# A transformer layer on eight cores: feed-forward pieces in four strips, sines straight from the tanh, phase weights on SyncE's queue

## The chip, the cores and the metric
The kernel runs on the 8 cores of one Trainium2 chip, two dies of four cores. Each core has TensorE (PE, matmuls into PSUM), VectorE (DVE), ScalarE (ACT), GpSimd (POOL) and SyncE (SP), which here only issues DMAs. The metric is the device time of the slowest core, in microseconds (us).

## The reference
One layer over x of 2048 x 128: attention with 16 heads of 8, whose queries and keys have an amplitude and a phase, a layer norm, and a feed-forward network whose two inner matrices are butterflies of nine stages over 512.
```python
q_amp = softplus(x @ Wq_amp.T);  q_phi = pi * tanh(x @ Wq_phi.T)      # the same for k
q_amp = q_amp / sqrt(mean(q_amp**2, -1) + 1e-6)                         # per head
scores = (q_amp cos(q_phi) . k_amp cos(k_phi) + q_amp sin(q_phi) . k_amp sin(k_phi)) / sqrt(8)
scores = where(causal, scores * exp(log_scale)[head], -inf)
x1 = layernorm(x + softmax(scores) @ v @ Wo.T)
h  = gelu(butterfly(x1 @ W_exp + b_exp, up) + up_bias)
out = layernorm(x1 + butterfly(h, down) @ W_con + b_con + down_bias)
```

## The kernel before
Core r takes queries r, r+8, ...: 256 queries against all 2048 keys, each tile of 128 keys with those queries that may see it. The 2304 columns (256 queries, 2048 keys) are cut into five units of 512 (the last has 256). Nothing schedules the work but the order in which each engine's code is written, and semaphores.

**Front.** For each unit PE projects x to amplitudes and to phases (`project`, L398); the weights for the amplitudes are loaded by ACT at the top, those for the phases (`w_sb[:, 2:4]`, L676) by ACT behind x of unit 0, the scales of the heads (`q_scale`, `scale_sb`, L677 and L678) behind these. DVE bounds the amplitudes (L899), ACT takes exp and log, DVE adds and squares; PE sums the squares by head (L408), ACT turns the sums into reciprocal roots (`rms`, L715), PE spreads them (`spread`, L415). ACT takes the tanh of the phases (L695), the absolute value comes from ACT for unit 0 (L700) and from DVE for the others (L916), and ACT takes cosine and sine (L708, L709). DVE normalises the amplitudes (L926, L927), multiplies them into cosine and sine (`turn`, L940) and splits the result into two float16 parts (`split_hi` L944, `split_lo` L948). DMAs place the parts into `kq`: SP (L369), but POOL for the queries of unit 0 (`place_queries`, L806). For the keys of a unit SP issues four copies once the high part is there and two more once the low part is.

**Slots.** Attention runs in 42 slots, numbered n. A slot is one tile of keys for some of the 16 heads: score matmuls (L510, on 64 rows each), two small ones for the mask (L516), an exp by ACT (L732) and value matmuls (L543), whose weights are the 9 columns of one head and whose sums go to the strip of 32 PSUM partitions of that head. In slot n PE issues the scores of n, the values of n - 2, and then what the table `STEPS` puts there. Slot 8 is the first that needs the keys of unit 1 (it waits for `placed[1]`), slot 24 those of unit 2, slot 31 those of unit 4.

**Feed-forward beside it.** The butterflies become matrices. POOL multiplies out their low four stages (`lo_mat`, L335 and L338, ready as `lo_wide`, L819) and middle three (`mid_mat`, ready as `mid_wide`, L823), DVE does the upper two (`hi_stage`, L973 and L975). PE multiplies the pieces (L444 for the up matrix, L452 for the down matrix): 16 pieces of one matmul each, of 128 x 128 weights and 128 or 129 moving columns, in the slots that `STEPS` gives as (step, first slot, bank). DVE takes the results out of PSUM in `feed_forward_beside(n)`, and the later units are turned and split in `units_beside(n)`, both in the order of n. Ahead of the slots PE runs `keep_warm` (L421), matmuls of zeros whose result nobody reads. Behind the slots come the closing chain of layer norms, GELU and the last products.

Of the kernel before, what the change touches and what calls it, by code (L numbers as in the profile page):

```python
# [67 lines left out]
STEPS = ((("up_lo", 0), 3, 0), (("up_lo", 1), 5, 1), (("up_mid", 0), 12, 0), (("up_mid", 1), 14, 1),  # L68
         (("down_mid",), 17, 0), (("down_lo",), 22, 1), (("up_turn",), 27, 0), (("o_turn", 0), 34, 0), (("attn_turn", 0), 37, 0), (("wo", 0), 39, 0))
# [57 lines left out]
def layer(nc, xT, xq, w_in, wo, log_scale, log_scale_rows, lead, lead_rows, max_lead, up_x, down_x, lo_coef, mid_coef, hi_coef,  # L127
# [24 lines left out]
    with ExitStack() as ctx:  # L152
# [223 lines left out]
        def _(pe):  # L376
# [55 lines left out]
            def step(s, i):  # L432
# [3 lines left out]
                if k in ("up_lo", "up_mid"):  # L436
# [7 lines left out]
                    ins = pe.matmul(m[:, i * (D + 1):(i + 1) * (D + 1)], wide[:, 0, 2 * s[1] + i, :], up_feat[:, 2 * s[1] + i, :], start=True, stop=True)  # L444
                elif k in ("down_mid", "down_lo"):
# [6 lines left out]
                    ins = pe.matmul(m[:, i * D:(i + 1) * D], wide[:, 1, i, :], down_feat[:, i, :], start=True, stop=True)  # L452
# [219 lines left out]
        def _(act):  # L672
            act.dma_start(w_sb[:, 0:2, :], w_in[:, 0:2, :]).then_inc(amp_w_loaded, 16)
            act.preload_act_table_set(TABLE_EXP_LN)
            act.wait_ge(x_loaded[0], 16)
# [20 lines left out]

            def absolute_phase(u):

                act.wait_ge(tanh_done, u + 1)
                act.activation(trig[:, 0, UNITS[u]], trig[:, 1, UNITS[u]], ACT.Abs).then_inc(phase_abs_by_scalar, 1)  # L700

            def sines(u):

                if u in ABS_BY_SCALAR:
                    act.wait_ge(phase_abs_by_scalar, ABS_BY_SCALAR.index(u) + 1)
                else:
                    act.wait_ge(phase_abs, ABS_BY_VECTOR.index(u) + 1)
                act.activation(trig[:, 0, UNITS[u]], trig[:, 0, UNITS[u]], ACT.Sin, scale=-math.pi, bias=half_pi[:, 0:1])  # L708
                act.activation(trig[:, 1, UNITS[u]], trig[:, 1, UNITS[u]], ACT.Sin, scale=math.pi).then_inc(trig_done, 1)  # L709
# [607 lines left out]
```

## Time and profile before
| | us |
|---|---|
| runs (median of 3) | 109.01 (108.66 to 109.12) |
| profiled execution, its own time | 108.88 |
| its span, slowest core (core 3) | 107.3 |
| busy: PE, ACT, DVE, POOL | 86.4, 60.1, 57.9, 33.9 |
| PE's wait for the phase weights | 5.8 |
| first score matmul, slot 8, first closing GELU table load | 44.06, 53.19, 89.68 |

All times in the rows are microseconds from the start of the span on core 3. A row in order of time gives the start, the length, engine, line, operation, out<-in and the shapes; what stands in brackets is the idle time before it and what ended it. A float32 matmul appears as two passes, so "x8" in a chain is four matmuls.

### The profile page before, as it was taken

What the parts mean: (1) busy time and instruction counts of PE and PEld (TensorE: products, weight loads), DVE (VectorE), ACT (ScalarE), POOL (GpSimd) and SP (SyncE); (2) the same over time, 40 slices, a digit from 0 to 9 for tenths busy, and PEclk for the clock granted to TensorE, in tenths of its full rate; (3) what the DMA queues carried; (4) which work ended last, traced back from release to release, by engine and by line L of the source; (5) the groups of instructions that cost most, each with busy time, mean ns of one, the idle gap of its engine ahead of it and who ended that gap; (6) DMA issues with size and microseconds to landing.
All of it is one profiled execution on the core that took longest, in us unless ns stands there. A gap on an engine that the chain in (4) does not pass through costs nothing.

```text
span 107.3 us, 3099 instructions; the slowest of 8 cores (103.9 to 107.3 us)
## 1 busy us (share of the span) xinstructions
PE 86.4 (81%) x1111; PEld 51.2 (48%) x1111; DVE 57.9 (54%) x113; ACT 60.1 (56%) x88; POOL 33.9 (32%) x72
## 2 busy tenths in 40 slices
PE   3994049999999999299999999999999599757500
PEld 2750035322849687134434545555576376536400
DVE  4327200988579987799888588111251015545410
ACT  4009700448997191397798686877875679213000
POOL 4000004888788959888600000000000002020220
PEclk9999955799999999999999999999999999998555
DMA  2979999871001513043377452000000000000110
GB/s 13 270 173 294 245 133 153 117 191 41 0 12 41 130 24 98 0 113 96 91 192 194 133 147 55 24 0 6 0 6 6 3 6 9 0 0 0 32 35 6
DMA packets 9236, 8.29 MB, mean 77 GB/s; under 512 B 1600, under 2 KB 8256, under 8 KB 9216
## 3 DMA queue, kind: packets, MB, share of 16 engines
q1 hardware_dynamic: 8512, 7.50, 30.7%
q10 hardware_dynamic: 576, 0.27, 1.0%
q0 software_dynamic: 128, 0.26, 0.9%
q8 instruction: 11, 0.18, 0.8%
q14 instruction: 9, 0.07, 0.2%
HBM read 3.18 MB, written 0.13 MB: 31 GB/s over the span
## 4 chain that ended last, share of the span: by engine, by line
PE 47%; POOL 18%; DMA 15%; issue 8%; DVE 3%; ACTq 2%; POOLq 1%; ACT 1%; DVEq 0%
PE ps_o L543 14%; PE ps_s L510 11%; DMA scale_sb<-log_scale 10%; PE ps_m L543 5%; POOL fly_b L335 4%; POOL lo_mat L338 4%; POOL fly_a L335 4%; DMA xT_sb<-xT 3%; PE ps_m L444 3%; PE ps_m L452 3%; POOL lo_wide L819 2%; PE ps_o L622 2%; DMA kq<-parts 2%; POOL kq L806 1%; ACTq L677 1%
## 5 line engine op out<-in xcount | busy, mean ns | idle before, releaser
L732 ACT ACTIVATE prob<-ps_s 128x1024 f32<-128x1024 f32 (+10 forms) x42 | 35.2, 861 | 13.9 <-PE ps_s L516 13.6
L875 POOL TENSOR_TENSOR rstd<-lnv,minus_half 128x1 f32<-128x1 f32 x4 | 2.2, 554 | 47.8 <-DVE lnv L1011 47.8
L510 PE MATMUL ps_s<-kq 64*128 64x256 f16 (+15 forms) x256 | 15.1, 222 | 2.5 <-DMA kq<-parts 1.3
L543 PE MATMUL ps_o<-prob,v_ext 128*9 128x256 f32 (+7 forms) x256 | 16.9, 335 | 0.0
L421 PE MATMUL ps_s<-zeros 128*128 128x256 bf16 x95 | 13.2, 298 | 1.9 <-DVE zeros L1205 1.9
L510 PEld LDWEIGHTS ps_s<-kq 64*128 64x128 f16 x256 | 6.6, 94 | 10.7 <-issue 8.5
L421 PEld LDWEIGHTS ps_s<-zeros 128*128 128x128 bf16 x95 | 9.9, 106 | 3.7 <-issue 1.8
L683 ACT ACTIVATE soft<-soft 128x512 f32<-128x512 f32 (+1 forms) x5 | 2.9, 581 | 12.4 <-DVE soft L899 12.4
L398 PE MATMUL ps_m<-xT_sb,w_sb 128*128 128x256 f32 (+1 forms) x6 | 3.9, 786 | 5.8 <-DMA w_sb<-w_in 5.8
L516 PE MATMUL ps_s<-mask_cols,mask_keys 64*128 64x32 f16 (+3 forms) x84 | 7.9, 183 | 0.0
L948 DVE TENSOR_TENSOR parts<-trig,parts 128x1024 f16<-128x1024 f32 (+1 forms) x5 | 6.5, 1306 | 0.4
L940 DVE TENSOR_TENSOR trig<-trig,amp 128x1024 f32<-128x1024 f32 (+1 forms) x5 | 5.8, 1169 | 1.5 <-DVE amp L927 1.0
L398 PE MATMUL ps_s<-xT_sb,w_sb 128*128 128x512 f32 (+1 forms) x12 | 6.5, 656 | 0.0
L543 PE MATMUL ps_m<-prob,v_ext 128*9 128x128 f32 (+7 forms) x256 | 6.4, 227 | 0.0
L543 PEld LDWEIGHTS ps_o<-prob,v_ext 128*9 128x9 f32 x256 | 4.3, 89 | 3.3 <-issue 0.4
L398 PEld LDWEIGHTS ps_m<-xT_sb,w_sb 128*128 128x128 f32 x6 | 1.9, 329 | 7.8 <-issue 7.6
L899 DVE TENSOR_SCALAR soft<-ps_s 128x512 f32<-128x512 f32 x4 | 2.8, 688 | 4.9 <-PE ps_s L398 4.9
L708 ACT ACTIVATE trig<-trig,half_pi 128x512 f32<-128x512 f32 (+1 forms) x5 | 3.4, 673 | 2.9 <-DVE trig L916 2.9
L794 POOL TENSOR_SCALAR over<-over 128x1 f32<-128x1 f32 x1 | 0.2, 250 | 14.7 <-DVE over L1217 14.7
L338 POOL TENSOR_TENSOR lo_mat<-fly_a,fly_b 128x64 f32<-128x64 f32 x8 | 4.4, 544 | 1.1
L543 PEld LDWEIGHTS ps_m<-prob,v_ext 128*9 128x9 f32 x256 | 3.9, 90 | 1.2 <-issue 0.6
L335 POOL TENSOR_TENSOR fly_b<-lo_mat,lo_sb 128x64 f32<-128x64 f32 x8 | 4.3, 539 | 0.0
(148 smaller groups left out, 149.2 us busy)
## 6 DMA issues: line engine op xcount, KB each, us to landing
kq<-parts SPq DMA_DIRECT2D x20, 128.0 KB, 2.5
kq<-zeros SPq DMA_DIRECT2D x2, 576.0 KB, 12.5
xT_sb<-xT SPq DMA_DIRECT2D x4, 256.0 KB, 5.7
kq<-parts SPq DMA_DIRECT2D x10, 64.0 KB, 2.0
lo_sb<-lo_coef SPq DMA_DIRECT2D x1, 512.0 KB, 8.3
up_feat<-up_x SPq DMA_DIRECT2D x1, 258.0 KB, 13.6
w_sb<-w_in ACTq DMA_DIRECT2D x2, 128.0 KB, 6.9
down_feat<-down_x SPq DMA_DIRECT2D x1, 256.0 KB, 9.1
```

The lines of the kernel that those rows point to most:

```text
L335: ins = eng.tensor_tensor(pairs(t), pairs(y)[:, :, i:i + 1, :].broadcast_to([P, nb * nf // (2 * stride), 2, stride]), w[:, :, first:first ...
L338: link(eng.tensor_tensor(y, ta, tb, ALU.add))
L398: ins = pe.matmul(bank[:, a:a + cols.stop - cols.start], w_sb[:, 2 * kind + is_key, :], xT_sb[:, cols], start=True, stop=True)
L421: pe.matmul(bank[:, 0:NQ], zeros[:, 0:P], zeros[:, 0:NQ], start=True, stop=True)
L444: ins = pe.matmul(m[:, i * (D + 1):(i + 1) * (D + 1)], wide[:, 0, 2 * s[1] + i, :], up_feat[:, 2 * s[1] + i, :], start=True, stop=True)
L510: ins = pe.matmul(ps_s[:, 2 * s + j, col:col + w], kq[of, g, NQ + kt * P:NQ + (kt + 1) * P], kq[of, g, EDGE * kt:NQ], start=(i == 0), stop ...
L516: ins = pe.matmul(edge, mask_keys[of, :], mask_cols[of, None, :].broadcast_to([HALF, sl.used, EDGE]), start=False, stop=True)
L543: ins = pe.matmul(of_sums, v_ext[:, kt, h, :], prob[:, sl.n % NPROB, at:at + sl.w], start=False, stop=final)
L708: act.activation(trig[:, 0, UNITS[u]], trig[:, 0, UNITS[u]], ACT.Sin, scale=-math.pi, bias=half_pi[:, 0:1])
L732: ins = act.activation(prob[:, sl.n % NPROB, 0:2 * sl.span].rearrange("p (b q) -> p b q", b=2), ps_s[:, 2 * s:2 * s + 2, 0:sl.span], ACT.E ...
L940: dve.tensor_tensor(trig[:, :, c], trig[:, :, c], amp[:, None, c].broadcast_to([P, 2, WIDTH[u]]), ALU.mult).then_inc(turned, 1)
L948: dve.tensor_tensor(parts[:, u, 1, :, 0:WIDTH[u]], trig[:, :, UNITS[u]], parts[:, u, 0, :, 0:WIDTH[u]], ALU.subtract).then_inc(parts_split, 1)
```

## The change
Four things, in one edit.
1. Each feed-forward piece (L444, L452) and the matmul of `wo` for the first half becomes four matmuls over 32 columns of the weights each, writing 32 partitions each (`by_strips`, new).
2. ACT writes the tanh to `soft` and the sine reads it there, as soon as the tanh is done; DVE takes all absolute values, and only the cosine waits for them. What `turn` waits for is the cosine.
3. The phase weights are issued by SP behind the third x. On ACT, `scale_sb` and then `q_scale` follow the table load at the top.
4. Order: pieces and the DVE steps that serve them move back in the slots, `hi_stage(1, ..)` for the first bit from the front into slot 4, and the turns and splits of units 2 to 4 to later slots; `scale_queries` ahead of softplus(4); POOL places the queries two low stages ahead of `lo_wide` instead of behind the first pair of mid stages; the last `keep_warm` has 24 matmuls instead of 48. The wait of the exps for `pv_done` goes; that for the scores is on the instruction itself.

```diff
-STEPS = ((("up_lo", 0), 3, 0), (("up_lo", 1), 5, 1), (("up_mid", 0), 12, 0), (("up_mid", 1), 14, 1),
-         (("down_mid",), 17, 0), (("down_lo",), 22, 1), (("up_turn",), 27, 0), (("o_turn", 0), 34, 0), (("attn_turn", 0), 37, 0), (("wo", 0), 39, 0))
+STEPS = ((("up_lo", 0), 5, 0), (("up_lo", 1), 7, 1), (("up_mid", 0), 14, 0), (("up_mid", 1), 16, 1),
+         (("down_mid",), 19, 0), (("down_lo",), 25, 1), (("up_turn",), 29, 0), (("o_turn", 0), 34, 0), (("attn_turn", 0), 37, 0), (("wo", 0), 39, 0))
...
                 sp.dma_start(xT_sb[:, UNITS[u]], xT[:, UNITS[u]]).then_inc(x_loaded[u], 16)
+                if u == 2:
+                    sp.dma_start(w_sb[:, 2:4, :], w_in[:, 2:4, :]).then_inc(phi_w_loaded, 16)
...
+            def by_strips(out_, weights, data, start=True, stop=True):
+                for j in range(P // STRIP):
+                    of = slice(STRIP * j, STRIP * (j + 1))
+                    ins = pe.matmul(out_[of, :], weights[:, of], data, start=start, stop=stop)
+                return ins
...
-                    ins = pe.matmul(m[:, i * D:(i + 1) * D], wide[:, 1, i, :], down_feat[:, i, :], start=True, stop=True)
+                    ins = by_strips(m[:, i * D:(i + 1) * D], wide[:, 1, i, :], down_feat[:, i, :])
...
-                keep_warm(4 * WARM, ps_s[:, 0, :])
+                keep_warm(2 * WARM, ps_s[:, 0, :])
...
-            act.wait_ge(x_loaded[0], 16)
-            act.dma_start(w_sb[:, 2:4, :], w_in[:, 2:4, :]).then_inc(phi_w_loaded, 16)
+            act.dma_start(scale_sb[:, :], log_scale.broadcast_to([P, H])).then_inc(scale_loaded, 16)
             act.dma_start(q_scale[:, :], log_scale_rows).then_inc(scale_loaded, 16)
-            act.dma_start(scale_sb[:, :], log_scale.broadcast_to([P, H])).then_inc(scale_loaded, 16)
...
+            def sine(u):
+                act.wait_ge(tanh_done, u + 1)
+                act.activation(trig[:, 1, UNITS[u]], soft[:, UNITS[u]], ACT.Sin, scale=math.pi)
+            def cosine(u):
+                act.wait_ge(phase_abs, u + 1)
+                act.activation(trig[:, 0, UNITS[u]], trig[:, 0, UNITS[u]], ACT.Sin, scale=-math.pi, bias=half_pi[:, 0:1]).then_inc(cos_done, 1)
...
-                    if sl.n >= NPROB:
-                        act.wait_ge(pv_done, sl.n - NPROB + 1)
...
                     lo_stage(d, i)
+                if i == LO - 2:
+                    place_queries()
...
-                elif n == 12:
+                elif n == 22:
                     turn(4)
+                elif n == 24:
                     split_hi(4)
                     split_lo(4)
```

On PE, from the values of slot 1 (behind the scores of slot 3) to the values of slot 4, before: the first pieces (`lo_wide`) stand there, one full-width matmul behind each slot's values.
```order
L543 MATMUL ps_o<-prob,v_ext 9x256 x4
L444 MATMUL ps_m<-up_feat,lo_wide 128x129
L510 MATMUL ps_s<-kq 128x240 x4
L516 MATMUL ps_s<-mask_cols,mask_keys 128x2x16 x2
L543 MATMUL ps_o<-prob,v_ext 9x256 x4
L444 MATMUL ps_m<-up_feat,lo_wide 128x129
L510 MATMUL ps_s<-kq 128x240 x4
L516 MATMUL ps_s<-mask_cols,mask_keys 128x2x16 x2
L543 MATMUL ps_o<-prob,v_ext 9x256 x4
L444 MATMUL ps_m<-up_feat,lo_wide 128x129
```

The same stretch of PE in the changed kernel, from the values of slot 1 to the piece behind the values of slot 3.
```order
L551 MATMUL ps_o<-prob,v_ext 9x256 x4
L518 MATMUL ps_s<-kq 128x240 x4
L524 MATMUL ps_s<-mask_cols,mask_keys 128x2x16 x2
L551 MATMUL ps_o<-prob,v_ext 9x256 x4
L518 MATMUL ps_s<-kq 128x240 x4
L524 MATMUL ps_s<-mask_cols,mask_keys 128x2x16 x2
L551 MATMUL ps_o<-prob,v_ext 9x256 x4
L428 MATMUL ps_m<-up_feat,lo_wide 32x129 x4
```

The pieces of slots 3 and 4 are gone from here, and the first one, behind the values of slot 3, is four matmuls of 32 columns; slots 5 to 8 carry the four `lo_wide` pieces now.

On ACT, from the tanh of unit 0 on, before (`soft` and `trig` are in SBUF, the banks `ps_m`, `ps_o` hold projected phases; what an instruction waits for stands behind it).
```order
L695 ACTIVATE trig<-ps_m 128x512 [waits phi_made]
L700 ACTIVATE trig<-trig 128x512 [waits tanh_done]
L695 ACTIVATE trig<-ps_m 128x512 [waits phi_made]
L708 ACTIVATE trig<-trig,half_pi 128x512 [waits phase_abs_by_scalar]
L709 ACTIVATE trig<-trig 128x512
L695 ACTIVATE trig<-ps_o 128x512 [waits phi_made]
L708 ACTIVATE trig<-trig,half_pi 128x512 [waits phase_abs]
L709 ACTIVATE trig<-trig 128x512
```

ACT's same place in the changed kernel.
```order
L701 ACTIVATE soft<-ps_m 128x512 [waits phi_made]
L706 ACTIVATE trig<-soft 128x512 [waits tanh_done]
L701 ACTIVATE soft<-ps_m 128x512 [waits phi_made]
L711 ACTIVATE trig<-trig,half_pi 128x512 [waits phase_abs]
L706 ACTIVATE trig<-soft 128x512 [waits tanh_done]
L701 ACTIVATE soft<-ps_o 128x512 [waits phi_made]
L711 ACTIVATE trig<-trig,half_pi 128x512 [waits phase_abs]
L706 ACTIVATE trig<-soft 128x512 [waits tanh_done]
```

The absolute value of unit 0 is gone, the sine of a unit follows its tanh, and the cosine, now last, waits for DVE.

On DVE, from the down stage (L973) over the first normalisation (L926) to the split of unit 0 (L948), before.
```order
L973 TENSOR_TENSOR hi_a<-down_feat,hi_sb 128x512 [waits hi_loaded,ffn_loaded]
L973 TENSOR_TENSOR hi_b<-down_feat,hi_sb 128x512
L975 TENSOR_TENSOR down_feat<-hi_a,hi_b 128x512 [waits dve_chain]
L926 SCALAR_TENSOR_TENSOR amp<-ps_s,q_scale,amp 128x256 [waits down_hi_done,rms_spread]
L927 SCALAR_TENSOR_TENSOR amp<-ps_s,amp 128x256
L954 COPY v_ext<-ps_s 128x64x8 [waits normed,v_made]
L916 SCALAR_TENSOR_TENSOR trig<-trig 128x512 [waits tanh_done]
L940 TENSOR_TENSOR trig<-trig,amp 128x2x512 [waits trig_done]
L944 CAST parts<-trig 128x1024 [waits turned]
L916 SCALAR_TENSOR_TENSOR trig<-trig 128x512 [waits tanh_done]
L948 TENSOR_TENSOR parts<-trig,parts 128x1024 [waits parts_split]
```

DVE's same place in the changed kernel.
```order
L931 SCALAR_TENSOR_TENSOR amp<-ps_s,q_scale,amp 128x256 [waits rms_spread]
L932 SCALAR_TENSOR_TENSOR amp<-ps_s,amp 128x256
L921 SCALAR_TENSOR_TENSOR trig<-soft 128x512 [waits normed,tanh_done]
L959 COPY v_ext<-ps_s 128x64x8 [waits v_made]
L921 SCALAR_TENSOR_TENSOR trig<-soft 128x512 [waits tanh_done]
L945 TENSOR_TENSOR trig<-trig,amp 128x2x512 [waits cos_done]
L949 CAST parts<-trig 128x1024 [waits turned]
L921 SCALAR_TENSOR_TENSOR trig<-soft 128x512 [waits tanh_done]
L953 TENSOR_TENSOR parts<-trig,parts 128x1024 [waits parts_split]
```

The three operations of the down stage are gone from the front (they stand behind the split of unit 1 now), and the absolute value of unit 0 stands ahead of the first values.

## Rows read from the trace of the kernel before
**Rows 1.** The page: span, and the granted clock in 40 slices.
```profile
span 107.3 us, 3099 instructions; the slowest of 8 cores (103.9 to 107.3 us)
...
PEclk9999955799999999999999999999999999998555
```

**Rows 2.** Waits to 45 us (who <- whom: us in total, times, longest).
```profile
PE ps_m L398 <- DMA w_sb<-w_in: 5.8, 1, 5.8
...
DVE over L1217 <- DMA scale_sb<-log_scale: 5.7, 1, 5.7
```

**Rows 3.** ACT in order of time (start us, us, engine line op).
```profile
4.84 0.35 ACTq L676 DMA_DIRECT2D w_sb<-w_in  x1
5.22 1.40 ACTq L677 DMA_DIRECT2D q_scale<-log_scale_rows  x1
6.65 0.76 ACTq L678 DMA_DIRECT2D scale_sb<-log_scale  x1
...
23.95 0.69 ACT L715 ACTIVATE rinv<-ps_s,rms_eps 128x512 f32<-128x512 f32 x1 [1.44 <-PE ps_s L408]
...
27.84 0.60 ACT L695 ACTIVATE trig<-ps_m 128x512 f32<-128x512 f32 x1
```

**Rows 4.** DMA issues (copies, KB each, median us from issue to landing).
```profile
kq<-parts SPq DMA_DIRECT2D x20, 128.0 KB, 2.5
...
xT_sb<-xT SPq DMA_DIRECT2D x4, 256.0 KB, 5.7
...
mid_sb<-mid_coef SPq DMA_DIRECT2D x1, 192.0 KB, 11.0
...
q_scale<-log_scale_rows ACTq DMA_DIRECT2D x1, 0.5 KB, 8.5
...
scale_sb<-log_scale ACTq DMA_DIRECT2D x1, 8.0 KB, 10.3
```

**Rows 5.** The view of one tile, `w_sb`, over its three loads.
```profile
DMA to landing us min/median/max: 3.9/7.0/9.9
```

**Rows 6.** DVE in order of time.
```profile
18.80 0.69 DVE L899 TENSOR_SCALAR soft<-ps_s 128x512 f32<-128x512 f32 x1 [1.58 <-PE ps_s L398]
...
30.87 1.38 DVE L940 TENSOR_TENSOR trig<-trig,amp 128x1024 f32<-128x1024 f32 x1 [0.34 <-ACT trig L709]
...
33.70 2.07 DVE L948 TENSOR_TENSOR parts<-trig,parts 128x1024 f16<-128x1024 f32 x1
...
43.45 1.28 DVE L940 TENSOR_TENSOR trig<-trig,amp 128x1024 f32<-128x1024 f32 x1 [0.97 <-DVE amp L927]
```

**Rows 7.** Busy us by engine in a window, then granted clock, DMA share, GB/s.
```profile
13.00:14.00 1.00, 0.00 (x0) 0.00 (x0) 0.00 (x0) 0.00 (x0) 0.00 (x0) 0.64 1.14 159
```

**Rows 8.** The chain that ended last (start us, us, what).
```profile
48.12 0.42 PE ps_m L444 x2
...
77.46 0.36 PE ps_o L543 x8
...
78.58 0.55 PE ps_m L543 x16
...
79.50 0.31 PE ps_m L543 x32
```

**Rows 9.** PE in order of time.
```profile
37.38 4.86 PE L421 MATMUL ps_s<-zeros 128*128 128x256 bf16 x43
...
44.06 0.39 PE L510 MATMUL ps_s<-kq 64*128 64x256 f16 x4 [1.28 <-DMA kq<-parts]
...
53.19 0.36 PE L510 MATMUL ps_s<-kq 64*128 64x224 f16 x4
```

**Rows 10.** SP's copies of unit 1, in order of time.
```profile
45.60 3.92 SPq L369 DMA_DIRECT2D kq<-parts  x4
...
49.62 1.16 SPq L369 DMA_DIRECT2D kq<-parts  x2
```

**Rows 11.** POOL in order of time.
```profile
49.27 2.78 POOL L823 TENSOR_TENSOR mid_wide<-mid_mat,in 128x512 f32<-128x512 f32 x2
```

More of the change, by code:

```diff
@@ L443, in step @@
                     wide = lo_wide if k == "up_lo" else mid_wide
-                    ins = pe.matmul(m[:, i * (D + 1):(i + 1) * (D + 1)], wide[:, 0, 2 * s[1] + i, :], up_feat[:, 2 * s[1] + i, :], start=True, stop=True)
+                    ins = by_strips(m[:, i * (D + 1):(i + 1) * (D + 1)], wide[:, 0, 2 * s[1] + i, :], up_feat[:, 2 * s[1] + i, :])
                 elif k in ("down_mid", "down_lo"):
@@ L466, in step @@
                     pe.wait_ge(tail_loaded, 16 * 5)
-                    ins = pe.matmul(m[:, 0:D], attnT[:, s[1] * P:(s[1] + 1) * P], wo_sb[:, :], start=True, stop=True)
+                    ins = by_strips(m[:, 0:D], attnT[:, s[1] * P:(s[1] + 1) * P], wo_sb[:, :])
                 elif k == "x1_turn":
@@ L694, in tanh @@
                 act.wait_ge(phi_made, u + 1)
-                act.activation(trig[:, 1, UNITS[u]], phi_bank(u)[:, 0:WIDTH[u]], ACT.Tanh).then_inc(tanh_done, 1)
-            def absolute_phase(u):
+                act.activation(soft[:, UNITS[u]], phi_bank(u)[:, 0:WIDTH[u]], ACT.Tanh).then_inc(tanh_done, 1)
+            def sine(u):
                 act.wait_ge(tanh_done, u + 1)
[L700 to L709, printed above, removed]
+                act.activation(trig[:, 1, UNITS[u]], soft[:, UNITS[u]], ACT.Sin, scale=math.pi)
+            def cosine(u):
+                act.wait_ge(phase_abs, u + 1)
+                act.activation(trig[:, 0, UNITS[u]], trig[:, 0, UNITS[u]], ACT.Sin, scale=-math.pi, bias=half_pi[:, 0:1]).then_inc(cos_done, 1)
             def rms(g):
@@ L731, in exps @@
                     else:
-                        ins = act.activation(prob[:, sl.n % NPROB, 0:2 * sl.span].rearrange("p (b q) -> p b q", b=2), ps_s[:, 2 * s:2 * s + 2, 0:sl.span], ACT.Exp, scale=DOWN)
+                        ins = act.activation(prob[:, sl.n % NPROB, 0:2 * sl.span].rearrange("p (b q) -> p b q", b=2), ps_s[:, 2 * s:2 * s + 2, 0:sl.span], ACT.Exp, scale=DOWN).wait_op(scores_ready, sl.n + 1, "sem-ge")
                     ins.then_inc(exp_done, 1)
@@ L757, in _ @@
             tanh(0)
-            absolute_phase(0)
+            sine(0)
             tanh(1)
-            sines(0)
+            cosine(0)
+            sine(1)
             tanh(2)
-            sines(1)
+            cosine(1)
+            sine(2)
             tanh(3)
+            cosine(2)
             tanh(4)
-            for u in range(2, NU):
-                sines(u)
+            for u in (3, 4):
+                sine(u)
+                cosine(u)
             act.wait_ge(flag_ready, 1)
@@ L843, in _ @@
                     mid_stage(d, i)
-                if i == 0:
-                    place_queries()
             for d in (0, 1):
@@ L1243, in _ @@
             values(4)
-            normalise(1)
             for u in (0, 2):
                 values(u)
+            normalise(1)
             normalise(2)
```

50 lines of the change are left out of this document (26 added, 24 removed).

## The prediction
> **What bounds the kernel now.** I read the page first, then the waits of the first 45 us, the order of time of ScalarE (ACT), VectorE (DVE) and TensorE (PE) on the slowest core, core 3, and last the chain and the DMA queues. The page gives the span, 107.3 us, and the spread of the cores, 103.9 to 107.3 [rows 1]. The measured time of that execution, 108.88, lies 1.6 above its span, and the median of the runs, 109.01, is 0.1 above that.
>
> There are three stretches. In the first, up to the first score matmul at 44.06 [rows 9], two loads are waited for: PE stands 5.8 us before the first phase projection for the phase weights, and DVE 5.7 us for the scales [rows 2]. Both were issued on ACT's queue, at 4.84 and from 5.22 to 7.4 [rows 3]; the phase weights landed 9.9 us after their issue [rows 5], `q_scale` 8.5 and `scale_sb` 10.3 [rows 4]. DVE's `tensor_reduce` at L1217 can't start before 6.65 + 10.3 = 16.95; the bound of unit 3, behind it, starts only at 18.80, since PE's amplitudes(3) stands behind the phase projection that waited [rows 6]. In the second, from 44 to about 90, PE works without a gap: each slot is four score matmuls, four value matmuls and, in 17 slots, a piece of the feed-forward that takes 0.42 us of the chain [rows 8]. The third is the closing dependency chain, which the change touches nowhere but at wo.
>
> **Phase weights on SP, scales earlier.** SP issues 256 KB of x about every 0.45 us, and x lands 5.7 us after issue [rows 4]. The third x is issued near 1.95 and lands near 7.9; the phase weights, half its size, follow at about 2.4 and I take 8.5 to 9 for their landing. Before, they landed at 4.84 + 9.9 = 14.7 and ended a wait of 5.8 [rows 2], so PE's work ahead of them ends at about 9.1, and the wait goes. The x behind are later by half a load, near 10.2 for the fourth; amplitudes(3), over the fourth x, then ends near 11.5 instead of 18.7. What is late next is the scales: `scale_sb` is issued after the table load, at 2.8 instead of 6.65, and `q_scale` from about 3.6 to 5.0. With the latencies of the same loads before, 10.3 and 8.5 [rows 4], that is 13.1 and 12.1; but the bytes ahead of `scale_sb` are fewer now than at 6.65, and x, issued at that time, took 5.7, so I put it near 10.5 and take 12.1 for the later of the two (bounds 10.5 and 15). DVE's bound of unit 3 then starts at 12.3, against 18.80: **6.5 us earlier**.
>
> From there the same work as before follows. From bound(3) to the first `rms` activation it took 5.15 (18.80 to 23.95), and 3.9 more to the first tanh at 27.84 [rows 3, 6]. So rms starts at 17.5 and tanh(0) at 21.4.
>
> The trace also shows what the wait did to PE's clock: during the idle stretch the granted clock fell (mean 0.64 between 13 and 14 [rows 7]) and stood at 0.5, which is 1.2 GHz, for two slices of 2.7 us and part of a third [rows 1]. With the wait gone PE has no such stretch in the front; the half-speed projections are part of the 6.5 and not counted again.
>
> **Sines from the tanh.** ACT loses one `Abs` (L700), and DVE gets absolute_phase(0) (512 columns, as the bound at 0.69 [rows 6]) before values(1). ACT now alternates tanh, sine, tanh, cosine, so that cosine(0) ends about 2.4 after the start of tanh(0); DVE's absolute values and values(1) are through 2.85 after it. Turn(0) stood 3.03 behind tanh(0) before (30.87 against 27.84) [rows 3, 6]: gain 0.2, bounds -0.5 and 0.6. Between turn(0) and turn(1) DVE took 12.6 (30.87 to 43.45). In it split_lo(0) took 2.07, where turn(0), as large, took 1.38 [rows 6]; beside it GpSimd (POOL) widened `lo_wide`. The absolute values behind it were stretched as well, and one of them is now done earlier. After the change POOL stands there waiting for the very splits, as place_queries has moved ahead of the last lo stages. I take 1.3 off, bounds 0 and 1.5. Turn(1) then starts at 17.5 + 19.5 - 0.2 - 1.3 = 35.5 instead of 43.45, **8.0 earlier**. The first half of the down stage, three operations on half of turn(0)'s elements, some 2.1 us, sat in front of normalise(0), which waited for `rms` anyway; behind split_lo(1) it delays turn(2), 16 slots ahead of its use.
>
> **First scores.** PE runs without waiting from spread(1) on. Before, 48 idle matmuls began at 37.38 (43 of them on record, in 4.86 us [rows 9]), so they ended at 42.8; the 24 that are left save 2.7. With `rms` 6.4 earlier PE is free at 42.8 - 6.4 - 2.7 = 33.7. The query parts are placed by POOL right behind split_lo(0), at about 28.2, plus 1.1 of issue, 1.9 of landing and 0.6 until PE starts: 31.8. So the first score matmul comes at 33.7, 10.4 earlier than 44.06.
>
> **What takes over.** Slot 8 needs the keys of unit 1. Before, DVE began turn(1) at 43.45, SP issued the four copies of the high part from 45.60 and the last two from 49.62 to 50.78 [rows 10]; with 2.5 from issue to landing [rows 4] the last landed at 52.6, and slot 8 began at 53.19 [rows 9]. That margin of 0.6 is too small: DVE gains 8.0, PE 10.4 plus about 1 us before slot 8 (three pieces instead of four, and cheaper). PE reaches slot 8 at 33.7 + (53.19 - 44.06 - 1.0) = 41.8, but its keys land at 35.5 + 9.1 = 44.6, so PE waits near 2.8 and slot 8 starts at about 44.7, **8.5 earlier** than 53.19. The earlier start and the shorter warm-up are thus worth nothing beyond this point.
>
> **Pieces in strips.** A piece was one matmul of 128 columns of weights, 0.42 on the chain. Now it is four with 32 columns each, each writing its own 32 rows of PSUM, the form of the value matmuls. The nearest rows: four value matmuls of 144 columns take 0.36, and eight of 128 take 0.55 [rows 8], so a further round of four behind a first costs about 0.2. The piece is such a further round, straight behind the value matmuls. I take 0.21 (bounds: 0.17, and 0.36 for a round by itself). Behind slot 8 there are 13 pieces instead of 12: 12 x 0.42 = 5.0 becomes 13 x 0.21 = 2.7, and wo gives 0.2: **2.5 gained**, bounds 0.6 and 3.0.
>
> Against small matmuls stands the number of instructions, 8 passes for 2. The row of the smallest value matmuls has 32 passes in 0.31 us, 0.01 apiece [rows 8], so 8 of them issue in under 0.1 and don't set the piece. The Trainium skill (TensorEngine Tiling (Array Packing), Instruction Overhead) puts a fixed cost of about 60 cycles on each matmul; at 2.4 GHz and one after the other that would be 0.8 us for those 32 and, as an estimate from the page, 0.2 added to each piece, 0.41 in all and no gain. The row disagrees with it for matmuls in different strips, and I go by the row.
>
> **Covers further on.** POOL's `mid_wide` ended at 52.05 [rows 11] against a first mid piece four slots behind 53.19. After: placement done at 29.3, two lo stages 2.5, `lo_wide` 2.6, six mid stages about 11 beside a busy DVE, widening 2.8: 48.5 to 50, against slot 14 and its piece near 50.5. The keys of unit 4 are now split behind take_down(down_mid), near 61, placed near 65.5 and needed at slot 31, near 66. DVE has the down-mid sums taken near 60, needed near 60.6. All three hold by under 2 us; I charge nothing, and 1.5 in the range.
>
> **Sum.** 107.3 - 8.5 - 2.5 = 96.3. The cores lay 3.4 apart [rows 1]; with the longest DMA wait gone another may be the slowest, so I add 0.1, and 1.6 outside the span: **98.0 us**.
>
> **The rivals.**
> (a) The clock falls in the new wait before slot 8. The trace had it fall about 4 us after PE's last work at 9.1 [rows 7]; a wait of 2.8 may be too short or not. Then some 5 us of slots, about as long as the worked part of the low stretch before [rows 1], run at 1.2 GHz; what is array time in them doubles, most of 2.5: +2, 100.
> (b) The scales are no earlier, since loads on ACT's queue go last whatever their time of issue. For it: phase weights and scales took 8.5 to 10.3 where x took 5.7 [rows 4]. Against: `mid_sb`, issued on SP at 4.80, took 11.0 [rows 4]. DVE's bound(3) would then start at 17.3, 0.35 behind the landing and 1.5 earlier, split and slot 8 some 3 earlier, with the pieces 107.3 - 3 - 2.5 + 1.6 = 103.4.
> (c) The loads on ACT's queue take turns with SP's and land soon. The phase weights took 9.9 [rows 5], which speaks against; then bound(3) waits only for PE, 11.6, and the time is 0.7 less, 97.3. The Trainium skill (DMA: Bandwidth & Descriptors, Queues, rings and completion order) has each DMA engine go round robin between its queues; by that rule the scales would be in at once.
> (d) Slower than before: the four strips don't overlap and each costs what the full piece costs. A piece is 1.68; 13 x 1.68 - 5.0 = +16.8 behind slot 8, so 96.3 + 2.5 + 16.8 + 1.6 = 117. The change is a loss as soon as a piece costs over about 1.3. The rows of 0.55 for eight value matmuls [rows 8] speak clearly against it.
> (e) The strips do nothing for the time, as DVE or a key transfer binds at slots 14, 25 or 31 instead: the 2.5 shrinks to 1 or less, 99.5 to 100.5.
>
> **How the numbers follow.** The forecast with its own bounds has 0.60, (a) 0.12, (b) 0.09, (c) 0.08, (d) 0.03, (e) 0.08. The range 95.3 to 102.0 takes in the forecast's bounds (scales at 10.5 to 15, pieces at 0.17 to 0.36), (a), (c) and (e) and leaves out (b) and (d). Some 0.5% is what a measurement of this kernel can tell from no change; only (d) and mishaps beyond it lie on the other side: faster 0.95, same 0.01, slower 0.04.
>
> **What would show it.** PE's wait for `w_sb` gone and amplitudes(3) done before 12; DVE's reduce of the scales near 12; tanh(0) near 21.4; first score matmul at 33 to 34; a wait of 2 to 3 us of PE at slot 8 for `kq`, with the granted clock at 1.0 behind it; pieces at about 0.2 on the chain. The forecast is wrong if the scales still land near 17, if the clock falls at slot 8, or if new waits of PE for misc_free, mid_ready or unit 4 sum to over 1.5.

## The result, and the profile of the changed kernel

The changed kernel takes 101.79 us (median of 4 runs, 100.48 to 106.09) against 108.87 before; the ratio is 0.927, with a 95% interval of 0.919 to 0.934. The profiled execution took 101.3 us, its span on the slowest core, now core 6, is 99.7. So it is 7 to 8 us faster where the prediction had 11 (98.0), and inside its range of 95.3 to 102.0. That execution lies 3.3 above the forecast. In some executions of most kernels one die runs at a lower clock or the whole takes over 1.5% longer than the fastest; the ratios leave these out, the medians contain them, and the profiled executions of the runs "unit 4 in slot 17" and "48 and order" below are such, so the figures need not agree.

The page: span and granted clock, which answer to [rows 1]. The long low stretch of the front is gone, and a short one stands near 45 us, where there was none before.
```profile
span 99.7 us, 3179 instructions; the slowest of 8 cores (96.9 to 99.7 us)
...
PEclk9999999999999999995899999999999999985555
```

The front. ACT in order of time, then the DMA issues (copies, KB each, median us from issue to landing), then DVE; they answer to [rows 3, 4, 6].
```profile
1.50 1.28 ACT L682 ACT_TABLE_LOAD   x1 [1.50 <-PEq L1310]
1.54 0.42 ACTq L683 DMA_DIRECT2D scale_sb<-log_scale  x1
1.99 0.45 ACTq L684 DMA_DIRECT2D q_scale<-log_scale_rows  x1
...
17.63 0.69 ACT L717 ACTIVATE rinv<-ps_s,rms_eps 128x512 f32<-128x512 f32 x1 [1.55 <-PE ps_s L409]
...
21.51 0.60 ACT L701 ACTIVATE soft<-ps_m 128x512 f32<-128x512 f32 x1
```
```profile
w_sb<-w_in SPq DMA_DIRECT2D x1, 128.0 KB, 6.0
...
scale_sb<-log_scale ACTq DMA_DIRECT2D x1, 8.0 KB, 5.3
q_scale<-log_scale_rows ACTq DMA_DIRECT2D x1, 0.5 KB, 6.3
```
```profile
11.71 0.16 DVE L1227 TENSOR_REDUCE over<-scale_sb 128x1 f32<-128x16 f32 x1
12.34 0.69 DVE L904 TENSOR_SCALAR soft<-ps_s 128x512 f32<-128x512 f32 x1 [0.48 <-PE ps_s L399]
...
24.03 1.23 DVE L945 TENSOR_TENSOR trig<-trig,amp 128x1024 f32<-128x1024 f32 x1
...
26.57 1.22 DVE L953 TENSOR_TENSOR parts<-trig,parts 128x1024 f16<-128x1024 f32 x1
...
35.55 1.28 DVE L945 TENSOR_TENSOR trig<-trig,amp 128x1024 f32<-128x1024 f32 x1 [0.98 <-DVE amp L932]
```
Bound(3) stands at 12.34, rms at 17.63, tanh(0) at 21.51 and turn(1) at 35.55: all within 0.15 of the forecast on this core (over the eight cores bound(3) lies between 11.26 and 13.74, turn(1) between 34.77 and 36.74). But bound(3) did not wait for the scales: they were in by 1.99 + 6.3 = 8.3, and the reduce ran as soon as DVE came to it. It waited 0.48 for PE, whose amplitudes(3) had stood for the fourth x, as PE in order of time shows:
```profile
11.14 1.10 PE L399 MATMUL ps_s<-xT_sb,w_sb 128*128 128x512 f32 x2 [0.96 <-DMA xT_sb<-xT]
...
33.76 0.39 PE L518 MATMUL ps_s<-kq 64*128 64x256 f16 x4
...
41.48 0.40 PE L428 MATMUL ps_m<-up_feat,lo_wide 128*32 128x129 f32 x8
44.20 0.37 PE L518 MATMUL ps_s<-kq 64*128 64x224 f16 x4 [2.31 <-DMA kq<-parts]
...
69.93 0.36 PE L518 MATMUL ps_s<-kq 64*128 64x16 f16 x16 [1.85 <-DMA kq<-parts]
```
The first score at 33.76 and slot 8 at 44.20, behind a wait of 2.31 for the keys of unit 1, are the forecast's too (33.7 and 44.7). The last row, slot 31, is what it did not have: another 1.85 for the keys of unit 4.

The same core in windows of 2 us (busy us by engine PE, PEld, DVE, ACT and POOL, granted clock, DMA share, GB/s):
```profile
42.00:44.00 2.00, 0.00 (x0) 0.00 (x0) 1.72 (x4) 0.15 (x1) 1.71 (x4) 1.00 0.50 138
44.00:46.00 2.00, 1.80 (x28) 0.98 (x28) 1.90 (x3) 0.92 (x1) 1.86 (x3) 0.71 0.00 0
46.00:48.00 2.00, 2.00 (x26) 0.54 (x22) 1.62 (x4) 1.27 (x2) 1.73 (x2) 0.50 0.00 0
```
PE did nothing from 41.88 to 44.20, and within the next microsecond the granted clock fell to 0.5, that is 1.2 GHz. It did so on five of the eight cores, behind waits of 2.11 to 2.35; on cores 1, 3 and 7, with 2.03 to 2.13, it stayed at 1.00.

The chain that ended last, from the piece at 53.57 to slot 31 (start us, us, what). Before, it ran on PE throughout here ([rows 8] has pieces of it).
```profile
53.57 0.22 PE ps_m L428 x8
...
54.91 0.44 DVE up_feat L1116
55.44 0.70 DVE hi_a L978
56.13 0.62 DVE hi_b L978
...
60.19 0.70 DVE trig L945
...
61.05 0.70 DVE down_feat L1038
...
61.85 0.44 DVE parts L949
...
62.35 0.54 SPq L370
...
65.60 4.08 DMA kq<-parts
...
69.93 0.36 PE ps_s L518 x16
```
A piece in strips takes 0.22 in the chain, for 0.42 before. From 54.91 on the chain leaves PE: DVE takes up_mid out of PSUM, does both upper stages of up (L978, L980), then turn(4), the down-mid sums (L1038) and split(4), SP issues the copies, and the last of them lands at 69.7. PE's own work between, with eight of the 13 pieces, is hidden by this in this execution. DVE had itself waited for that piece of PE, as DVE in order of time shows:
```profile
54.91 0.43 DVE L1116 COPY up_feat<-ps_m 128x258 f32<-128x258 f32 x1 [1.53 <-PE ps_m L428]
```
This wait is 1.52 to 1.53 on all five cores whose clock fell and 0.18 to 0.88 on the three others. So what the low clock cost PE went on into DVE's chain and the keys of unit 4.

How long all cores took from slot 8 to slot 31 shows both effects at once, for this kernel and those of the next section (one profiled execution each, us):

| kernel | least | mean of the middle two | most |
|---|---|---|---|
| before | 23.84 | 23.85 | 24.21 |
| changed | 23.13 | 24.49 | 25.73 |
| changed, pieces full width | 24.27 | 25.70 | 27.10 |
| changed, unit 4 in slot 17 | 23.13 | 23.57 | 24.64 |
| changed, 48 idle matmuls | 22.69 | 23.21 | 23.93 |
| both of these | 22.86 | 23.82 | 25.64 |
| changed, again | 23.13 | 24.13 | 24.86 |
| changed, order on DVE | 21.80 | 23.19 | 24.58 |
| 48 and order | 21.68 | 21.68 | 21.91 |
| 48 and order, again | 21.67 | 21.85 | 22.59 |
| 48, order, full width | 24.26 | 24.27 | 24.27 |
| 48, order, keys of unit 1 earlier | 21.68 | 21.92 | 22.29 |
| before, loads only | 23.85 | 23.85 | 23.85 |
| before, strips only | 21.95 | 22.58 | 23.90 |

The forecast had 23.84 - 2.5 + 0.2 (for wo, which lies behind slot 31) = 21.54. Core 6, which the profile calls slowest, took 25.73.

### The profile page after: what moved, and what is told of

It reads as the page before. It is cut to its first block, busy times and chain, and to the rows that moved or that the text cites. A ratio compares the mean times of both kernels' runs of the same rounds, so it can differ in the third digit from the quotient of the medians.

```text
span 99.7 us, 3179 instructions; the slowest of 8 cores (96.9 to 99.7 us)
## 1 busy us (share of the span) xinstructions
PE 80.8 (81%) x1189; PEld 48.5 (49%) x1189; DVE 56.7 (57%) x114; ACT 59.8 (60%) x87; POOL 30.2 (30%) x72
## 4 chain that ended last, share of the span: by engine, by line
PE 44%; DVE 18%; DMA 15%; SPq 8%; issue 8%; DVEq 1%; ACT 1%; POOLq 1%; POOL 1%
DMA xT_sb<-xT 8%; PE ps_s L518 7%; DMA kq<-parts 7%; SPq L370 6%; PE ps_o L551 6%; PE ps_m L551 5%; PE ps_s L422 3%; PE ps_s L416 3%; DVE amp L932 2%; PE ps_s L433 2%; PE ps_s L399 2%; PE ps_s L627 2%; DVE trig L945 2%; PE ps_m L416 2%; PE ps_m L428 2%
## 5 line engine op out<-in xcount | busy, mean ns | idle before, releaser
L551 PE MATMUL ps_o<-prob,v_ext 128*9 128x256 f32 (+7 forms) x256 | 17.8, 349 | 0.0
L422 PE MATMUL ps_s<-zeros 128*128 128x256 bf16 x71 | 10.6, 308 | 1.9 <-DVE zeros L1215 1.9
L422 PEld LDWEIGHTS ps_s<-zeros 128*128 128x128 bf16 x71 | 7.6, 110 | 3.4 <-issue 1.8
L953 DVE TENSOR_TENSOR parts<-trig,parts 128x1024 f16<-128x1024 f32 (+1 forms) x5 | 5.6, 1117 | 0.4
L524 PEld LDWEIGHTS ps_s<-mask_cols,mask_keys 64*128 64x128 f16 x84 | 4.3, 97 | 0.1
L399 PEld LDWEIGHTS ps_s<-xT_sb,w_sb 128*128 128x128 f32 x12 | 2.6, 250 | 3.2 <-issue 2.8
L745 ACT ACTIVATE hidT<-ps_s,up_bias_sb 128x128 f32<-128x128 f32 x4 | 1.5, 367 | 4.5 <-PE ps_s L627 4.4
L334 POOL TENSOR_TENSOR fly_a<-mid_mat,mid_sb 128x32 f32<-128x32 f32 x6 | 3.7, 614 | 0.7
L811 POOL DMA_DIRECT2D kq<-parts x4 | 2.3, 586 | 4.7 <-DVE parts L949 4.4
L409 PE MATMUL ps_s<-soft,of_head 128*32 128x512 f32 (+1 forms) x10 | 3.0, 556 | 0.8 <-DVE soft L916 0.8
```

What stands on the lines that cost most here:

```text
L334: ins = eng.tensor_tensor(pairs(t), pairs(y)[:, :, i:i + 1, :].broadcast_to([P, nb * nf // (2 * stride), 2, stride]), w[:, :, first:first ...
L399: ins = pe.matmul(bank[:, a:a + cols.stop - cols.start], w_sb[:, 2 * kind + is_key, :], xT_sb[:, cols], start=True, stop=True)
L409: return pe.matmul(bank[at:at + STRIP, 0:n], of_head[:, 0, :], soft[:, UNITS[u]], start=True, stop=True)
L422: pe.matmul(bank[:, 0:NQ], zeros[:, 0:P], zeros[:, 0:NQ], start=True, stop=True)
L524: ins = pe.matmul(edge, mask_keys[of, :], mask_cols[of, None, :].broadcast_to([HALF, sl.used, EDGE]), start=False, stop=True)
L551: ins = pe.matmul(of_sums, v_ext[:, kt, h, :], prob[:, sl.n % NPROB, at:at + sl.w], start=False, stop=final)
```

## The experiments

Each was timed in five rounds beside the kernel before, on the chip that its group shared. The three groups ran on different chips, so the ratios of a group are compared with each other. The theory was that two losses stand behind slot 8: the fall of the clock after the wait, and DVE with the copies of unit 4. Its rival was that only one of them counts, or that the strips are worth less than their row.

**Strips undone.** Every piece and wo one matmul again.
```diff
-                for j in range(P // STRIP):
-                    of = slice(STRIP * j, STRIP * (j + 1))
-                    ins = pe.matmul(out_[of, :], weights[:, of], data, start=start, stop=stop)
-                return ins
+                return pe.matmul(out_, weights, data, start=start, stop=stop)
```


> The changed kernel with each feed-forward piece and wo again as one matmul of 128 columns. If the strips give what the step of the prediction says (13 pieces at 0.21 less each, wo 0.2), it is 2.5 slower than the changed kernel: 103.4. If the keys of unit 4 set the time of slot 31 whatever PE does, the later PE only fills its wait of 0.7 to 1.85 there, and the strips are worth 1.0 or less: 101.9 or under. If the larger number of small matmuls costs elsewhere (the stalls of 0.9 for issue late in the slots), less still.

Measured: 103.62, ratio 0.949 (0.935 to 0.962). By the ratio that is 103.3 (101.8 to 104.7), near the 103.4 that was expected if the strips give all they should; but the changed kernel did not run in this group, so the price of the strips can't be read from it. From slot 8 to slot 31 it takes 25.70 in the middle, for 24.49 and 24.13 in the two profiles of the changed kernel, so the strips saved 1.2 to 1.6 there and not 2.7. In the trace the wait at the first down_lo piece is gone on all cores and that at slot 31 on seven: the later PE fills them. The clock fell on seven cores, behind waits of 1.50 to 1.99 at slot 8.

**Unit 4 early.**
```diff
-                elif n == 22:
+                elif n == 17:
                     turn(4)
-                elif n == 24:
                     split_hi(4)
                     split_lo(4)
```


> The changed kernel with turn(4) and both splits of unit 4 in slot 17, where DVE stood idle for 1.5 us, instead of slots 22 and 24. If PE's wait at slot 31 (0.7 to 1.85 by core) is a loss of its own, it goes and the time falls by 1.2 to 99.7. If it only takes in what another bound holds back anyway (DVE's pieces now later by 0.3, PE waits at the first down_lo piece), it stays at 100.9.

Measured: 102.80, ratio 0.936 (0.926 to 0.947). The wait at slot 31 is gone on all eight cores. The changed kernel has 0.927 above and 0.937 below, on other chips, so no gain in time can be told. The traces say more. On core 7, the only one that kept its clock, PE now waits 1.23 at the first down_lo piece, and slot 8 to slot 31 takes 23.13, as in the changed kernel with the clock up (23.13 to 24.09). On the seven others, whose clock fell, it waits at most 0.34 there, and the stretch takes 23.4 to 24.6, for 24.3 to 25.7. **So the wait was in part a symptom**: DVE's chain up to take_down is longer by split(4), and what PE does not lose at slot 31 it can lose there.

**48 idle matmuls.**
```diff
-                keep_warm(2 * WARM, ps_s[:, 0, :])
+                keep_warm(4 * WARM, ps_s[:, 0, :])
```


> The changed kernel with 48 idle matmuls ahead of the slots again instead of 24. PE then gets to slot 8 some 2.7 us later, just when its keys land, and its wait of 2.0 to 2.3 there is gone or under 0.5. If the fall of the clock in that wait costs 1.3 us on the cores that show it, granted clock stays at 1.0 through 44 to 49 on all cores, slot 8 starts as before (43.4 to 45.1) and the time falls by 1.0 to 1.5, to 99.6. If the fall costs nothing since keys or DVE set the pace behind slot 8, it stays at 100.9; if PE's late start delays slot 8, it is slower by up to 0.7.

Measured: 100.11, ratio 0.926 (0.914 to 0.938). No core's clock falls, slot 8 stands at 43.7 to 46.7, and it waits at most 0.62. The spans are 96.2 to 99.1. PE now waits 0.47 to 1.40 for `down_feat` at the first down_lo piece on all cores (0 to 0.47 in the changed kernel): part of what the clock gave back DVE kept. The ratio is no lower than the 0.927 of the changed kernel and 0.011 below the 0.937, on other chips and with intervals that overlap; what the clock is worth in time is shown by the third group.

**Both.**

> Both of the two edits before: unit 4 early and 48 idle matmuls. If the two losses are independent, their gains add: 98.4. If the wait at slot 31 is only where the time of the low clock is caught up, the sum is no more than the larger of the two: 99.6.

Measured: 101.80, ratio 0.941 (0.933 to 0.950). The two gains don't add; the pair is slower than 48 alone in its median, though the intervals overlap. PE waits 0.98 to 2.45 at the first down_lo piece on all eight cores, and behind this wait the clock fell on cores 4 and 5 (waits of 2.29 and 2.20; these have the two longest stretches, 25.64 and 25.54) and not on cores 6 and 7 (2.45 and 2.36). PE in order of time on core 6, at the first down_lo piece:
```profile
62.91 0.42 PE L428 MATMUL ps_m<-down_feat,lo_wide 128*32 128x128 f32 x8 [2.45 <-DVE down_feat L1038]
```
That pointed to the cause: with the clock up DVE is busy from turn(1) to the take_down of down_mid with one gap of 0.96 on this core, and whatever is put ahead of that take_down is paid by PE. The next edit tests it.

**The changed kernel again**, as the measure of the second group.

> The changed kernel itself once more, beside the three below on one chip, as their measure. 100.5 to 101.5, with PE's wait of 2 to 2.4 at slot 8 for the keys on every core and the granted clock at 0.5 behind it on some cores; if the fall belonged to that one execution and not to the wait, no core shows it now.

Measured: 102.81, ratio 0.937 (0.929 to 0.945), which is 102.0 by the ratio and so above what was expected. The clock fell on seven of eight cores, behind waits of 2.15 to 2.64; core 3, with 2.47, kept it. So it belongs to the wait, though not to each one.

**Order on DVE.** With 48 idle matmuls, and:
```diff
-                elif n == 20:
-                    hi_stage(0, up_feat[:, :, :], 1, up_hi_done)
-                elif n == 21:
-                    link(dve.tensor_tensor(up_bias_sb[:, :], up_bias_sb[:, :], up_feat[:, :, D], ALU.add))
                 elif n == 23:
                     take_down(("down_mid",))
+                elif n == 24:
+                    hi_stage(0, up_feat[:, :, :], 1, up_hi_done)
+                elif n == 26:
+                    link(dve.tensor_tensor(up_bias_sb[:, :], up_bias_sb[:, :], up_feat[:, :, D], ALU.add))
```


> The kernel with 48 idle matmuls, and on DVE the second hi_stage of up (2.2 us) and the sum of biases (0.3) behind take_down of down_mid instead of ahead of it. If DVE, busy without a gap from turn(1) on, is what PE waits for at the first down_lo piece of slot 25 (0.5 to 1.4 us by core) and at slot 31 (0.2 to 0.4), both waits go and the time falls by 1.0 to 1.5 against the kernel with 48 alone, to 98.9. If PE sets the pace there and the waits only take in slack, it stays at 100.1; if up_turn in slot 29 now waits for the late hi_stage, it is slower.

Measured: 99.86, ratio 0.912 (0.905 to 0.920), against 0.937 for the changed kernel on this chip, with intervals apart. No core waits at the first down_lo piece or at slot 31, six of the eight need 21.68 us from slot 8 to slot 31, and the forecast's 21.54 is met to 0.14. The kernel with 48 alone did not run in this group, so what the order on DVE is worth by itself is read from the stretch, 21.68 for 23.21 in the middle, and not from the times.

**Loads alone, on the kernel before.**
```diff
+                if u == 2:
+                    sp.dma_start(w_sb[:, 2:4, :], w_in[:, 2:4, :]).then_inc(phi_w_loaded, 16)
...
-            act.wait_ge(x_loaded[0], 16)
-            act.dma_start(w_sb[:, 2:4, :], w_in[:, 2:4, :]).then_inc(phi_w_loaded, 16)
+            act.dma_start(scale_sb[:, :], log_scale.broadcast_to([P, H])).then_inc(scale_loaded, 16)
             act.dma_start(q_scale[:, :], log_scale_rows).then_inc(scale_loaded, 16)
-            act.dma_start(scale_sb[:, :], log_scale.broadcast_to([P, H])).then_inc(scale_loaded, 16)
```


> The kernel before with only the loads moved: phase weights on SP behind the third x, scale_sb and q_scale on ACT behind the table load. By the prediction's terms bound(3) moves from 18.8 to 12.3, the first score from 44.1 to 37.7, slot 8 from 53.2 to 46.8, and nothing behind it changes: 107.3 - 6.4 + 1.6 = 102.5. If the scales still land late (its rival b) slot 8 comes only 1.5 earlier and the time is 107.3. If the change is more than its loads in the front (sines, order), this is slower than the changed kernel by 1.5 to 2.

Measured: 106.21, ratio 0.957 (0.948 to 0.966), which is 104.2 for 108.9, where 102.5 was expected. DVE on core 6 in order of time, and PE's first score:
```profile
11.38 0.69 DVE L899 TENSOR_SCALAR soft<-ps_s 128x512 f32<-128x512 f32 x1
...
23.79 1.41 DVE L940 TENSOR_TENSOR trig<-trig,amp 128x1024 f32<-128x1024 f32 x1 [0.34 <-ACT trig L709]
...
26.64 1.34 DVE L948 TENSOR_TENSOR parts<-trig,parts 128x1024 f16<-128x1024 f32 x1
...
35.00 1.23 DVE L940 TENSOR_TENSOR trig<-trig,amp 128x1024 f32<-128x1024 f32 x1 [0.98 <-DVE amp L927]
```
```profile
37.85 0.39 PE L512 MATMUL ps_s<-kq 64*128 64x256 f16 x4 [2.16 <-DMA kq<-parts]
```
Bound(3) stands at 11.38, and the loads alone bring turn(1) to 35.0, where the whole change has 35.55. From turn(0) to turn(1) it is 11.2 here, where this core took 12.35 before, so the 1.3 that the prediction took off that stretch came with the loads and did not need the move of place_queries: split_lo(0) takes 1.34 for 2.07, as it now runs ahead of POOL's widening of `lo_wide` (at 29.03 on this core) and not beside it. What the move does give is the first score: on seven of the eight cores it waits 1.69 to 2.20 here for the queries that POOL places, a wait that the changed kernel has on one core (0.49). Slot 8 stands at 47.2 to 48.9, where 46.8 was expected. Behind that wait the clock fell on cores 0 and 6, where slot 8 comes 10.58 behind the first score and not 9.13 as on the others.

**Strips alone, on the kernel before.** The edit is that of the change to L444, L452 and wo.

> The kernel before with only the 12 pieces behind slot 8, the four ahead of it and wo in strips. By the prediction's price of 0.21 less for each, slot 8 comes up to 0.8 earlier (less if its keys hold it, whose margin is 0.6), and 12 x 0.21 + 0.2 go behind it: 2.7 to 3.3 less, 105.7 to 106.3. If DVE binds at the first down_lo piece (it waited there only 0.25 us for PE before), up to 1 us of that is given back as a wait of PE for down_feat: 106.7 to 107.3.

Measured: 106.90, ratio 0.982 (0.975 to 0.989). Core 3, PE in order of time:
```profile
66.29 0.43 PE L427 MATMUL ps_m<-down_feat,lo_wide 128*32 128x128 f32 x8 [1.11 <-DVE down_feat L1040]
```
All eight cores wait there, 0.28 to 1.11; before, one did, for 0.33. Core 3, the slowest, waits another 0.92 for DVE at a piece before. The strips are worth 2.0 us here (1.3 to 2.7 by the interval) where the first forecast had 2.7 to 3.3; the time is that of the rival, that DVE binds at the first down_lo piece.

**The third group** has the kernel with 48 and the later hi_stage as its measure.

> The kernel with 48 idle matmuls and the later hi_stage once more, as the measure of the three below on one chip: 99.0 to 99.9, no wait of PE for DVE at slot 25 or for keys at slot 31, granted clock 1.0 from 34 to 84 on every core.

Measured: 99.59, ratio 0.904 (0.893 to 0.915). The clock stays up through the slots. Three cores have 0.61 to 0.68 of wait at slot 31, where none was expected, so that margin is thin. Core 3, PE in order of time, slot 8 and slot 31:
```profile
46.85 0.36 PE L518 MATMUL ps_s<-kq 64*128 64x224 f16 x4
...
68.52 0.36 PE L518 MATMUL ps_s<-kq 64*128 64x16 f16 x16
```

> The same with 24 idle matmuls, so that only the order on DVE differs from the changed kernel. If the fall of the clock behind the wait at slot 8 costs array time of its own, 1.2 to 1.5 us on the cores that show it, this is slower than the kernel with 48 by 1.0 to 1.5. If the 24 extra idle matmuls did nothing and the later hi_stage gave the whole gain, the two are equal.

Measured: 101.83, ratio 0.926 (0.915 to 0.936), against 0.904. The trace is clearer than the intervals, which touch. Core 5, slots 8 and 10, are 3.28 apart here; on core 3 above it is 1.89 (46.85 to 48.74):
```profile
44.52 0.56 PE L518 MATMUL ps_s<-kq 64*128 64x224 f16 x4 [2.10 <-DMA kq<-parts]
...
47.80 0.37 PE L518 MATMUL ps_s<-kq 64*128 64x224 f16 x4
```
Four cores need 23.16 to 23.20 to slot 31, 1.5 more than 21.68, and none of the four waits there. The clock fell on six cores, behind waits of 2.10 to 2.67 at slot 8; core 7, with 2.77, the longest, kept it and needs 21.80. The extra idle matmuls are not quite free: slot 8 stands 9.0 behind turn(1) on average with 48 and 8.8 with 24 (9.1 and 8.6 to 8.7 without the order on DVE), so they cost 0.2 to 0.5 ahead of slot 8.

> 48 idle matmuls, the later hi_stage, and every piece and wo again as one matmul of 128 columns. With neither DVE nor the clock in the way a piece costs its 0.42 instead of 0.21 on PE: 13 x 0.21 + 0.2 = 2.9 slower than the kernel with strips, 102.2. If DVE, a key transfer or anything else still holds PE behind slot 8, the difference is 1.5 or less.

Measured: 102.63, ratio 0.942 (0.935 to 0.949), against 0.904 and 99.59 for the same with strips, so 3.0 slower in the medians where 2.9 was expected. The chain of its slowest core has, for each piece:
```profile
44.67 0.42 PE ps_m L426 x2
```
Slot 8 to slot 31 takes 24.27, so 13 pieces in strips save 24.27 - 21.68 = 2.59, or **0.20 each**. No core waits for DVE or for keys in that stretch.

**Keys of unit 1 earlier.** On top of 48 and the later hi_stage, normalise(2) moves behind the splits of unit 1, with 40 idle matmuls.
```diff
                     split_hi(1)
                     split_lo(1)
+                    normalise(2)
...
-                keep_warm(4 * WARM, ps_s[:, 0, :])
+                keep_warm(40, ps_s[:, 0, :])
```


> The kernel with 48 idle matmuls and the later hi_stage, with normalise(2) (0.86 us with its wait) behind the splits of unit 1 instead of ahead of turn(1), and 40 idle matmuls instead of 48 (0.87 less). If PE and the keys of unit 1 meet at slot 8 and PE sets the pace from there, everything behind moves by 0.8: 98.6. If DVE's work up to take_down is still what binds, it stays at 99.4, and PE waits at the first down_lo piece; if a new idle stretch ahead of slot 8 lets the clock fall again, it is slower by about 1.

Measured: 99.50, ratio 0.909 (0.901 to 0.917). No difference from its measure (0.904) can be told. The mean start of slot 8 moved from 45.2 to 44.8 only. Why no more was not tried.

## Why the prediction was right and where it missed

**Loads: right in time, wrong in what was late.** DVE's bound(3) came at 12.34 for 12.3; to the tenth that is luck, as the cores lie between 11.26 and 13.74. The forecast had it wait for the scales (12.1); they landed 5.3 and 6.3 us after issue, by 8.3, and issue began at 1.54, beside the table load, not behind it. That is rival (c): loads on ACT's queue are served early. Its 0.7 did not come, since the fourth x held PE for 0.96. Rival (b) fell. The rule of the Trainium skill (DMA: Bandwidth & Descriptors, Queues, rings and completion order), that a DMA engine goes round robin between its queues, fits these landings of 5.3 and 6.3 us. The 10.3 and 8.5 us of the same loads in the kernel before [rows 4] look less like it, and why they took so long was not tried.

**Sines and the stretch to turn(1): right in size.** Turn(0) follows tanh(0) by 2.52, 0.5 less than before, where 0.2 was charged and 0.6 was the bound; turn(0) to turn(1) is 11.52 for 11.3. That split_lo(0) was slow beside POOL's widening holds, but the move of place_queries was not needed for the 1.3: with the loads alone it is 11.2.

**First score and slot 8: right.** 33.76 for 33.7; slot 8 at 44.20 for 44.7, with a wait of 2.31 for 2.8.

**Strips: the price was right, the gain was not.** 0.22 in the chain for 0.21, and 0.20 saved each. The row of 32 small passes held against the 60 cycles per matmul of the Trainium skill (TensorEngine Tiling (Array Packing), Instruction Overhead): at the 0.41 a piece estimated from the page they would have been worth nothing, and they are worth 2.6 us once nothing else binds. For wo nothing can be told: behind slot 31 the cores took 29.8 on average before and after.

**The step that failed is "Covers further on", and with it the choice of no fall of the clock.** That step charged nothing and put 1.5 into the range. On core 6 the sum of the miss is: slot 8 0.5 earlier than forecast, slot 8 to 31 4.2 longer (25.73 for 21.54), behind it 0.3 shorter (29.77 for 30.07), and the 0.1 added for another core not needed, in all 3.3. The 4.2 has two parts.

- Rival (a), given 0.12: the clock fell behind the wait. From slot 8 to slot 11 core 6 takes 4.16 where cores 1 and 3, whose clock stayed, take 2.70: 1.46 lost. It was priced at 2. The forecast took an idle stretch of 2.8 for probably too short; 2.1 to 2.6 were enough on most cores, and 1.5 to 2.0 with full-width pieces. The kernel before shows this already, at its first scores on core 7:
```profile
42.56 0.40 PE L510 MATMUL ps_s<-kq 64*128 64x256 f16 x4 [1.71 <-DMA kq<-parts]
...
53.17 0.37 PE L510 MATMUL ps_s<-kq 64*128 64x224 f16 x4
```
Behind the wait of 1.71 the granted clock is 0.50 from 46 to 48, and slot 8 comes 10.61 behind the first score; on the seven other cores, which wait 0 to 1.28 there, it is 9.12 to 9.13. That is 1.48 lost, the same price as here, and it stood in the trace of the kernel before.

- Rival (e), given 0.08: DVE and a key transfer bind at slots 25 and 31. On cores 3, 7 and 1, with the clock up, slot 8 to slot 31 takes 23.13, 23.31 and 24.09, that is 1.5 to 2.4 lost; on core 6 it is 25.73 - 21.68 - 1.46 = 2.6, of which 1.85 is the wait at slot 31, 0.41 one for ACT's exp at 59.63 and 0.3 in no wait. The prediction had DVE take down_mid near 60, needed near 60.6, and the keys of unit 4 placed at 65.5: it was done at 61.74 and 69.7. The first of these delays cost PE a wait of 0.27 to 0.47 on seven cores, and none on core 6, which the clock had made late itself. The cover of `mid_wide` held, done at 47.05 where 48.5 to 50 was forecast. The covers were weighed one by one, though both that failed stand in one queue on DVE, behind the two hi_stages now in slots 4 and 8, and the keys of unit 4 behind take_down. The prediction's own limit, new waits over 1.5 in sum, was passed by the 1.85 at slot 31 alone, and the granted clock behind slot 8, which it wanted at 1.0, was 0.5.

The two were held as alternatives to the forecast and to each other, and both came at once. That is why the time stands at the upper edge of the range, and that it is still inside is partly luck: the edge was drawn for either rival alone, 100 and up to 100.5. They also don't add simply: undoing one lets the other bind harder (48 idle matmuls raised the wait for DVE to 1.40, and with unit 4 early as well it reached 2.45), and only full clock together with the later hi_stage gave 21.68.

On one chip the loads alone took 4.3% off and the strips alone 1.8%; the whole change took 6.3%. The whole is thus about the sum of these two, and what the sines and the new order brought on top can't be told, as each figure is good to 0.7 to 0.9. With 48 idle matmuls and the later hi_stage it is 8.8%.

## What to carry to other kernels

When a change makes the bounding engine faster, add up the work of the next engine in its queue from one point where it must hand over to the next, as one sum; margins judged one by one miss that each delay is passed on. A wait that is removed by moving work forward in a full queue comes back as a wait for what stood behind it. Idle work that ends where a known wait would end can keep the clock up at a small cost: here 24 matmuls of zeros more gave back about 1.5 us behind the wait on the cores whose clock had fallen, and cost 0.2 to 0.5 ahead of it. What a wait does to the clock can be looked for in the kernel before, on all its cores and not on the slowest alone.

## What the runs showed of the hardware

Waits of 1.5 to 3.3 us at slot 8, after dense work, were followed by the low clock on some cores and not on others in one execution, and the longer wait was not always the one (2.77 kept it where 2.10 did not); once down, three slots took 4.16 instead of 2.70. A load of 8 KB issued on ACT's queue at 1.54, among 256 KB loads on SP's, landed in 5.3 us; the same load issued at 6.65 took 10.3 [rows 3, 4]. ACT's first two issues started at 1.54 and 1.99, beside a table load that ran from 1.50 to 2.78. And of the six copies of unit 4 one took 3.0 to 4.1 us from issue to landing on every core, against a median of 2.3 for that size; on core 6 it was the last, with 4.08, the longest single piece of the chain in this stretch; why was not tried.
